# Key, value and query work of 50 token tiles moved from two stages into the second edge pass

**Profiler page.** The page is one execution under the profiler, slowest core; times in us unless marked ns, Lnnn a source line. Parts: engine busy times, 40 slices in busy tenths (PEclk is TensorE's granted clock), DMA queues, the critical chain, the costliest instruction groups (busy, mean ns, idle before and its releaser), DMA issues.

```text
span 6878.6 us, 109869 instructions
## 1 busy us (share of the span) xinstructions
PE 5413.6 (79%) x22741; PEld 4081.3 (59%) x22741; DVE 3230.2 (47%) x11045; ACT 2714.1 (39%) x7086; POOL 3704.7 (54%) x4242
## 2 busy tenths in 40 slices
PE   3477677666666679665888998888887699999999
PEld 2244444444444468543666666666665588888888
DVE  8822222211111144685666666666665344444443
ACT  3333333322222222111555555555554244444443
POOL 2377777777777633242777777777775111111110
PEclk6688988888888789886999999999998799999999
DMA  6444444455555533343555555555554200000000
GB/s 140 141 125 124 125 124 126 125 137 136 139 137 137 124 94 107 96 160 103 132 132 132 132 132 132 132 132 132 132 132 98 81 25 25 25 25 25 25 24 7
DMA packets 467778, 724.35 MB, mean 105 GB/s; under 512 B 114934, under 2 KB 350446, under 8 KB 466505
## 3 DMA queue, kind: packets, MB, share of 16 engines
q0 software_dynamic: 171232, 467.42, 25.4%
q1 hardware_dynamic: 296170, 253.62, 15.2%
HBM read 580.12 MB, written 140.64 MB: 105 GB/s over the span
## 4 chain that ended last, share of the span: by engine, by line
POOL 37%; PE 28%; issue 20%; DVE 7%; DMA 5%; DVEq 1%; ACT 1%; POOLq 1%; SPq 0%; ACTq 0%
POOL reg L971 35%; PE psB L1606 9%; PE psA L1645 5%; DMA reg<-t_hs,sidx 3%; PE psB L1170 2%; PE psT L1364 1%; PE psB L1560 1%; PE psT L1570 1%; PE psA L1170 1%; DMA reg<-t_xn,sidx 1%; POOL nb L932 1%; POOL reg L994 1%; PE psB L1233 1%; PE psT L1265 0%; PE psB L1353 0%
## 5 line engine op out<-in xcount | busy, mean ns | idle before, releaser
L971 POOL DMA_INDIRECT reg<-t_xn,sidx x1632 | 1547.6, 948 | 590.9 <-issue 476.6
L971 POOL DMA_INDIRECT reg<-t_hs,sidx x1632 | 1552.4, 951 | 503.0 <-issue 474.4
L1170 PE MATMUL psB<-reg 128*128 128x257 f32 x4896 | 1552.4, 411 | 300.6 <-DMA reg<-t_hs,sidx 286.1
L1170 PEld LDWEIGHTS psB<-reg 128*128 128x128 f32 x4896 | 904.5, 200 | 590.6 <-issue 290.7
L1459 PE MATMUL psA<-reg,fold 128*128 128x257 f32 x3264 | 1032.4, 398 | 175.4 <-DVE nb L2521 165.3
L2521 DVE SCALAR_TENSOR_TENSOR nb<-psA,reg 128x257 f32<-128x257 f32 x1632 | 665.8, 420 | 700.1 <-DMA reg<-t_xn,sidx 594.7
L2115 DVE TENSOR_TENSOR reg<-psT,slot_c 128x1024 f32<-128x1024 f32 x204 | 249.8, 1225 | 1584.7 <-PE psB L1170 1584.3
L1851 ACT COPY reg<-psB 128x257 f32<-128x257 f32 x1630 | 604.8, 371 | 792.2 <-PE psB L1170 752.2
L1170 PE MATMUL psA<-reg 128*128 128x257 f32 x1632 | 569.7, 467 | 395.2 <-DMA reg<-t_hs,sidx 384.4
L1459 PEld LDWEIGHTS psA<-reg,fold 128*128 128x128 f32 x3264 | 569.4, 189 | 431.8 <-DVE nb L2521 347.6
L932 POOL TENSOR_TENSOR nb<-nb,half 128x1 f32<-128x1 f32 x350 | 190.9, 563 | 1091.0 <-DVE nb L1980 1047.1
(11 more groups left out here) (442 smaller groups left out, 6788.5 us busy)
## 6 DMA issues: line engine op xcount, KB each, us to landing
t_sum<-reg SPq DMA_DIRECT2D x408, 128.5 KB, 3.2
reg<-t_qk SPq DMA_DIRECT2D x1632, 16.1 KB
reg<-t_hs,sidx POOLq DMA_INDIRECT x1632, 2.8
reg<-t_xn,sidx POOLq DMA_INDIRECT x1632, 3.2
nb<-in_x SPq DMA_DIRECT2D x100, 128.0 KB, 3.9
nb<-t_xnT SPq DMA_DIRECT2D x100, 128.0 KB, 3.4
t_sum<-zrow SPq DMA_DIRECT2D x5, 1285.0 KB
t_qk<-zrow SPq DMA_DIRECT2D x50, 128.5 KB
```

Of the source, the lines that this page charges most:

```text
L971: nc.gpsimd.indirect_dma_start(out=GR[:, slot, 0:D], out_offset=None, in_=table_[:, :], in_offset=bass.IndirectOffsetOnAxis(ap=sidx[:, h, ...
L1170: return mm(psums[:, 0:D1], SEL[:, s, :], GR[:, ring_slot, :], start=True, stop=True)
```

**Timings so far.**

- median of 3 runs: 6869.52 us (6865.16 to 6871.49)
- the profiled execution: 6880.41 us, span 6878.6 us
- busy over the span: TensorE 5413.6 us, VectorE 3230.2, ScalarE 2714.1, GpSimd 3704.7
- 4000 to 5000 us, within the second edge pass: TensorE 893.77 us, VectorE 637.79, ScalarE 541.62, GpSimd 756.63; clock 1.00; 132 GB/s
- 5500 to 6878 us, the last stage: TensorE 1353.82 us, VectorE 625.24, ScalarE 573.01, GpSimd 225.50; clock 1.00; 23 GB/s
- transposes by the flip helper (L1126) in the last stage: 273 ns each (median)

**Task.**

```python
x  = x + ffn(LN(x))                       # token stage: x2
xn = LN(x)                                # token stage: xn2
# edge attention over the graph: second edge pass
s  = sum(q(xn)[dst] * k(xn)[src], -1) * D**-0.5 + edge_weight * we + be
p  = exp(s - segment_max(s, dst)[dst])
out = segment_sum(v(xn)[src] * p / segment_sum(p, dst)[dst], dst)
# linear attention over all nodes
xr = xn / norm(xn) * g_pre * 16
q, k, v = split(xr @ w_qkv, 3)            # 4 heads of 32
q  = softmax(q, over the 32 of a head) * 32**-0.5
k  = softmax(concat(mem_k, k), over the nodes)
context = einsum('hdn,hen->hde', k, concat(mem_v, v))
mix = rmsnorm(einsum('hde,hdn->nhe', context, q) @ w_out + b_out) + xn
x  = x + LN(LN(xn + out + xn @ ws + bs) ... ff ...) + mix
x  = x + experts(LN(x))                   # last stage
```

**Change tried.** The token stage keeps the norm, the turn and `w_qk`. It stores the turned tile in a new table, and the squared norm of a token is no longer summed from `xn2` but worked out from its variance and the root of it (`f_all`). The second edge pass runs 34 iterations of 48 chunks; beside the chunks of the first 17, three tiles each are read back turned, multiplied by `w_qkv`, evicted, softmaxed and stored, and beside the next 17 keys and values are read back and summed, with the sum kept in PSUM. The slots' rows then share one PSUM buffer, since the other is taken. The last stage reads the turned tile instead of turning it. The two tables `t_x3` and `t_xn3` are dropped.

```diff
 # token stage, VectorE
+                for s in range(2):
+                    near(stt(f_all[:, bass.ds(2 * g + s, 1)], nbuf(s, 4110, 1), nbuf(s, 4110, 1), nbuf(s, 4107, 1),
+                             ALU.mult, ALU.mult))
-            def squares(g):
-                for s in range(2):
-                    near(stt(nbuf(s, 2816, D), nbuf(s, 768, D), 1.0, nbuf(s, 768, D), ALU.mult, ALU.mult,
-                             accum_out=nbuf(s, 4111, 1)))
...
                     tt(nbuf(s, 1280, D1), psA[s][:, 0:D1], qk_bias[:, :], ALU.add).then_inc(sg["ev_a"], 1)
-                    (evictions of values, keys and queries, maximum, softmax)
 # token stage, TensorE
                     last.then_inc(sg["mm_a"], 1)
-                    need(pe, "P4", "q_max", t - 1)
-                    for k in range(KD):
-                        last = mm(psB[s][:, 0:3 * HID], nbuf(s, 1024 + k * P, P), w_qkv[:, k, :],
-                                  start=(k == 0), stop=(k == KD - 1))
-                    last.then_inc(sg["mm_b"], 1)
 # token stage, SyncE
-            def store_kv_q(g):
+            def store_turned(g):
                 for s in range(2):
                     t = 2 * g + s
+                    hold("P4", "xT_sb", t + 1)
+                    sp.dma_start(t_xn2T[tile_rows(t), :], nbuf(s, 1024, D)).then_inc(std[s], 16)
 # second edge pass, TensorE, beside chunk cc of iteration it
+            def keys(it, cc):
+                u, j = TRIO * it + cc // 16, cc // 16
+                if cc % 16 != 3 or isinstance(u, int) and u < 1:
+                    return
+                pe.wait_ge(xT_in[j], xT_base[j] + 16 * it + (0 if j == 0 else 16))
+                need(pe, "C1", "q_max", u - 1)
+                for k in range(KD):
+                    last = mm(psT[1][:, 0:3 * HID], turn_xT[j][:, k * P:(k + 1) * P], w_qkv[:, k, :],
+                              start=(k == 0), stop=(k == KD - 1))
+                last.then_inc(sg["mm_b"], 1)
+            def contexts(it, cc, last=False):
+                if cc % 16 == 10:
+                    need(pe, "C2", "q_exp", t + 1)
+                    mm(psT[1][:, D:D + HID + 1], turn_key, back_kv[j][:, HID:2 * HID + 1], start=False,
+                       stop=(last and j == 2)).then_inc(sg["mm_a"], 1)
 # second edge pass, VectorE
+            def keys(it, cc):
+                if cc % 16 == 7:
+                    need(v, "C1", "mm_b", t + 1)
+                    wait(v, r1_st[j], r1_base[j] + 16 * (it if j > 0 else it - 1))
+                    ts(kv[:, HID:2 * HID], psT[1][:, 2 * HID:3 * HID], f, None, ALU.mult)
+                    ts(kv[:, 0:HID], psT[1][:, HID:2 * HID], f, padneg[:, bass.ds(t, 1)],
+                       ALU.mult, ALU.add).then_inc(sg["ev_b"], 1)
+                    link(ts(turn_top, psT[1][:, 0:HID], f, None, ALU.mult))
+                    tt(kmax[:, :], kmax[:, :], kv[:, 0:HID], ALU.max).then_inc(sg["hs_ok"], 1)
+                    link(red(turn_red[:, 0:HEADS], q3, AX.X, ALU.max))
+                    tt(q3, q3, turn_red[:, 0:HEADS]..., ALU.subtract).then_inc(sg["q_max"], 1)
+                if cc % 16 == 13:
+                    (sum of the exponentials, reciprocal, scale, product: the query)
+            def contexts(it, cc):
+                if cc % 16 == 2:
+                    tt(turn_dif, back_kv[j][:, 0:HID], kneg[:, :], ALU.subtract).then_inc(sg["q_max"], 1)
 # second edge pass, ScalarE: the exponential of a query tile beside cc % 16 == 1, of a key tile beside cc % 16 == 14
 # second edge pass, slots' rows
-                    last = tr(psT[m % 2][:, i * P:(i + 1) * P],
+                    last = tr(psT[0][:, i * P:(i + 1) * P],
-                        if not (first and m < 2):
-                            pe.wait_ge(selt_ok, it * 12 + m - 1)
+                        pe.wait_ge(selt_ok, it * 12 + m)
 # last stage
+                    sp.dma_start(nbuf(s, 1024, D), t_xn2T[tile_rows(t), :]).then_inc(ld[s], 16)
-                    flip("P6", s, 256, psB[1], s * 512, name=None)
-                    cp(nbuf(s, 1024, 512), psB[1][:, s * 512:(s + 1) * 512])
+                    cp(nbuf(s, 1280, D), psB[1][:, s * 512 + D:(s + 1) * 512])
```

More of the change, by code:

```diff
@@ L316, in build @@
         side_r1 = [flat_nb[:, 5728 + j * D:5728 + (j + 1) * D] for j in range(TRIO)]
+        turn_xT = side_xT
+        turn_kv = [flat_nb[:, 2400 + j * D:2400 + (j + 1) * D] for j in range(TRIO)]
+        turn_q = [flat_nb[:, 3168 + j * HID:3168 + (j + 1) * HID] for j in range(TRIO)]
+        turn_top, turn_exp, turn_dif, turn_key = (flat_nb[:, 3552 + i * HID:3552 + (i + 1) * HID] for i in range(4))
+        turn_red = flat_nb[:, 4064:4064 + 2 * HEADS]
+        back_kv = [flat_nb[:, 4096 + j * D1:4096 + (j + 1) * D1] for j in range(TRIO)]
+        mem_exp = flat_nb[0:MEM, 4880:4880 + P]
         side_var = flat_nb[:, 6496:6512]
@@ L381, in build @@
         z_in = [sem("z_in0"), sem("z_in1")]
+        q_st = [sem(f"q_st{j}") for j in range(TRIO)]
         zeroed = sem("zeroed")
@@ L458, in need @@
             eng.wait_ge(s, b + value)
+        xT_base = [16 * n for n in (2 * NA - 1, 2 * NA, 2 * NA - 1)]
+        x_base = [16 * n for n in (NA - 1, NA, NA)]
+        r1_base = [16 * n for n in (NA - 1, NA, NA)]
         def stored(eng, ph, c, s, g, per=1):
@@ L803, in _ @@
                 qk_stored(sp, s, NG)
-                stored(sp, "P4", "d", s, NG, 2)
+                stored(sp, "P4", "d", s, NG)
             phase_end(sp, 4)
[L808 to L813, removed]
+            for j in range(TRIO):
+                t = (j + 2) % TRIO
+                sp.dma_start(turn_xT[j], t_xn2T[tile_rows(t), :]).then_inc(xT_in[j], 16)
             sp.dma_start(fb, t_flag[0:1, 0:C].to_broadcast([P, C])).then_inc(flag_in, 16)
@@ L834, in query_rows, with keys, keys_end, bring_back @@
                         sp.dma_start(ZQ[0:FEW, z0 + k, :], t_qk[bass.ds(at, FEW), :]).then_inc(z_in[h % 2], 16)
-            def body(it, first=False, last=False):
+            def keys(it, h, end=False):
+                u, j = TRIO * it + h // 2, h // 2
+                if h % 2 == 1:
+                    t = u - 1
+                    if isinstance(t, int) and t < 0:
+                        return
+                    if not end:
+                        need(sp, "C1", "mm_b", t + 1)
+                        sp.nop(nofuse=True)
+                        sp.dma_start(turn_xT[j], t_xn2T[tile_rows(t + TRIO), :]).then_inc(xT_in[j], 16)
+                    need(sp, "C1", "ev_b", t + 1)
+                    sp.nop(nofuse=True)
+                    sp.dma_start(t_kv[tile_rows(t), :], turn_kv[j]).then_inc(r1_st[j], 16)
+                else:
+                    t = u - 2
+                    if isinstance(t, int) and t < 0:
+                        return
+                    need(sp, "C1", "res_ok", t + 1)
+                    sp.nop(nofuse=True)
+                    sp.dma_start(t_q[tile_rows(t), :], turn_q[(j + 2) % TRIO]).then_inc(q_st[(j + 2) % TRIO], 16)
+            def keys_end(it, h):
+                keys(it, h, True)
+            def bring_back(t, j):
+                sp.dma_start(back_kv[j][:, 0:D], t_kv[tile_rows(t), :]).then_inc(x_in[j], 16)
+            def contexts(it, h):
+                t, j = TRIO * it + h // 2 - 53, (h // 2 + 2) % TRIO
+                if h % 2 == 0 and not (isinstance(t, int) and (t < 0 or t + TRIO >= NT)):
+                    need(sp, "C2", "mm_a", t + 1)
+                    sp.nop(nofuse=True)
+                    bring_back(t + TRIO, j)
+            def contexts_begin(it, h):
+                if h == 0:
+                    keys(it, h)
+                    for j in range(TRIO):
+                        sp.wait_ge(r1_st[j], r1_base[j] + 16 * (NA if j > 0 else NA - 1))
+                    for j in range(TRIO):
+                        bring_back((j + 2) % TRIO, j)
+                else:
+                    contexts(it, h)
+            def body(it, beside, first=False, last=False):
                 for h in range(GPI):
@@ L842, in body @@
                         store_group(2, g - 4, h)
+                    beside(it, h)
             query_rows(0, 0, True)
[L844 to L847, removed]
+            body(0, keys, first=True)
+            with sp.Fori(1, NA - 1) as it:
+                body(it, keys)
+            body(NA - 1, keys_end)
+            body(NA, contexts_begin)
+            with sp.Fori(NA + 1, NI - 1) as it:
+                body(it, contexts)
+            body(NI - 1, contexts, last=True)
             for g in range(NGR - 4, NGR):
@@ L850, in _ @@
             all_stored(2)
+            for j in range(TRIO):
+                sp.wait_ge(q_st[j], 16 * (NA if j > 0 else NA - 1))
             carry_rows(2)
-            phase_end(sp, 6)
+            phase_end(sp, 5)
             def load(g):
@@ L1486, in step, with keys_end, contexts_begin, contexts_end @@
                 sum_chunk(psS[at % 2], at % B, at).then_inc(sum_ps, 1)
```

(234 more changed lines are left out.)

86 lines of the change are left out of this document (19 added, 67 removed).

**After the run.** Faster: a run takes 1.6% less time than it did.

The changed kernel takes 6759.06 us (median of 4 runs, 6753.64 to 6772.9) against 6869.51 before: a ratio of 0.9841, interval 0.9829 to 0.9854. That is 110.5 us less, where 155 less had been forecast.

What follows compares the result with a forecast made beforehand. VectorE's order was taken to bound the token stage, GpSimd's gathers the second edge pass, TensorE the last stage, with the key-value loop standing between. 6870 - 80 - 85 - 15 + 25 = 6715 us, range 6655 to 6785.

Steps and rivals of the forecast that it cites:

- 80 us off the token stage: Token stage: with squares, second root, evictions and query softmax taken out, 175 us instead of 257, 80 us less.
- 85 us off for the loop over keys and values: Between token stage and second edge pass: the loop summing keys and values goes as a stage, 85 us less.
- 15 us off the last stage: Last stage, TensorE's: loses four transposes of 273 ns a pair, 27 us at most, 15 taken.
- 25 us back for the edge pass and its ends: Second edge pass: 20 us allowed for VectorE bursts halting TensorE, plus 5 for the new crossing and tail.
- a VectorE burst of 2.4 us: Second edge pass: such a burst halts a TensorE 89% busy with two score buffers; 20 us allowed.
- 7 us a pair: Token stage: about 4.5 us of VectorE and 5.5 of GpSimd a pair, with store landings between, 175 us in all.
- its strongest way to the other side: Edge pass and token stage: bursts and products add 250 us, stores keep the token stage's old pace; 7020 us; slower 0.03.
- the pass's new crossing and tail: Ends of the second edge pass: 5 us more allowed.

**Why the prediction was right in direction and short in size.**

The forecast was 6715 us in a range of 6655 to 6785, from four terms: 80 us off the token stage, 85 us off for the loop over keys and values, 15 us off the last stage, and 25 us back for the edge pass and its ends. The measured 6759.06 us lies in the range, but only 110.5 of the 155 us came. That is 1.6% of the time, under the 2% from which a kernel counts as faster here; the prediction had given faster 0.95 and the same 0.02. The errors did not all point one way: by the two profiles the token stage gave 47 us too little, and the edge pass cost 13 us less than allowed.

The main cause of the gain is that the loop over keys and values no longer stands as a stage of its own. From the last turn of the token stage to the first gather of the edge pass it was 103.5 us and is 19.9, 83.6 us less, as forecast. With the loop of the old kernel cut to 6 of 50 tiles and nothing else changed, that kernel took 6799.29 us, 68.5 us less: 1.56 us for each tile left out.

The forecast that the edge pass would take this work in for about 20 us was right in kind and somewhat high. From first to last gather it grew by 7.4 us, 2044.1 to 2051.5. The reason given was that a VectorE burst of 2.4 us would halt a full TensorE. The traces do not bear that out: in 818 us of the first half TensorE waited 38.4 us for VectorE's scores, where the kernel before has 59.2. With three more evictions for each tile on VectorE the kernel took 6749.41 us, no more than without; but in that run pauses of VectorE, which add up to more than these evictions take, nearly vanished, so it does not price the bursts alone. TensorE's products are what counts: with them doubled the kernel took 6821.16 us, 64 us more, about 1.3 us a tile. So the pass had room for about one set of products, though TensorE shows 744.49 us busy of 818.60 in that half; nearly all the rest it spent waiting for VectorE's scores (38.4 us) and ScalarE's copies (34.4). The page "Perfetto Trace Analysis" of the Trainium skill (section "Per-instruction lifecycle") says that a TensorE instruction's end is computed from its size and not observed. No run here shows how far such computed ends are off.

The step that failed is the token stage: 7 us a pair from busy times on VectorE and GpSimd "with landings of stores between", 80 us less in all. It gave 32.8 us, 252.9 to 220.1 from first to last turn, and 9.2 us a pair (220.1 over 24). The forecast named the stores, and its strongest way to the other side had them hold the stage at its old pace, but its sum counted only engines. After VectorE's work had left, the stage was set by the order in which SyncE issues stores. The turned tiles of a pair, ready some 6.5 us before in the pair looked at, were stored behind the next pair's normed tokens; ScalarE's copy into the same buffer waited 197.9 us in all for that store, the products and the next norm waited for the copy, and SyncE waited 71.6 us for the norms. With the same stores issued in another order (tokens, turned tiles of the pair before, normed tokens) the stage took 154.3 us and the kernel 6688.73 us, 70 us less, at unchanged bytes. With the turned store alone moved the stage took 167.8 us, with the tokens' alone 196.2. So a stage of 154.3 us was to be had, 98.6 us less than before where 80 were forecast, and the shortfall is this order. The page "DMA: Bandwidth & Descriptors" of the Trainium skill (section "Anatomy of one DMA — SWDGE (gpsimd) path", which is on transfers that GpSimd issues) says that any wait on a semaphore happens on the issuing sequencer before dispatch. The trace agrees for stores that SyncE issues: a store whose data were ready was issued at 2953.73 us, only after the waits of the stores ahead of it.

The last stage was forecast to lose 15 us of at most 27 for its 100 transposes of 273 ns. From the last gather to the first product of the experts nothing was added (181.4 us before, 180.8 after), where up to 5 us were allowed for the pass's new crossing and tail; from that product to the last of its kind 7.5 us are gone (1422.2 and 1414.7). The term was sized by the length of one transpose, but transposes overlap: in one pair the ten of the kernel before fill 1.12 us (6031.42 to 6032.54), and the six that stay fill 0.72 (5914.22 to 5914.94). By this pair four of them are worth 0.40 us, about 10 us over 25 pairs as an estimate, and not 27.

4.3 us of the difference between the two profiles lie ahead of the token stage, where nothing had changed. In the eight profiled executions the first turn lies between 2856.5 and 2867.8 us, so this is their spread and not the change.

**What to carry to other kernels.**

Work can leave a serial stage for a stage paced by another engine at little cost, but only up to the room of the next engine there (here TensorE, whose 744 us busy of 819 did not tell that its room was nearly gone); doubling the moved work shows it. Work for an engine that overlaps its instructions is priced by how far apart they start, not by the length of one. When the engine that bound a stage is relieved, follow one buffer round: copy, store, landing, and the next copy, with the store's place in the issuing engine's order as one of the steps. A store whose data are ready should not stand behind a wait for data that are made later.

**What the runs showed that was not expected.**

TensorE's granted clock fell in the token stage when it had less to do: 0.82 before (busy 167.19 of 252.90 us), 0.58 in the changed kernel (113.49 of 220.10), close to the lower of its two levels, 1.2 GHz. The products there, on the ring of waits, took 646 ns each instead of 499. With the stores in the better order the clock was 0.71 and the products took 586 ns on average; the median was 635 ns in both.

In the first half of the edge pass VectorE pauses once an iteration where the loop goes round. The timeline of the changed kernel:

```profile
3351.15 0.20 DVE L2546 TENSOR_TENSOR scb<-scol,ewb 128x16 f32<-128x16 f32 x1
3354.52 0.17 DVE L2197 COPY sidx<-src_c 128x8 int32 x1 [3.18 <-issue]
```

In 818 us such pauses of up to 3.6 us add up to 38.7 us, with 16.8 us more just behind them, and the queue that carries instructions moved 429 packets in the whole run, against 348 before. With three more evictions in the same loop the pauses came to 5.6 us and the packets to 365. The page "Runtime: NRT & Kernel Launch" of the Trainium skill (section "Instruction fetch mechanics") says that a taken branch whose target is not at hand has to fetch it before execution goes on; the packets and the place of the pause agree with it, but that the pauses are such fetches is not shown by a run of its own. Nor is their price: from first to last gather the kernel with them took 2051.5 us, and the one almost without them, with its additional evictions, 2050.1.
